# Last turn of an attention stage: five of eight sequences' products on GpSimd, three on VectorE

## What was changed

In the last turn alone, sequence 3 is given to GpSimd for both products. Its query is copied from PSUM into SBUF by ScalarE. VectorE makes only sequence 2's products in its second group, and one sum over two sequences still reads both from `own`; the sum of the scores is moved behind the sums of GpSimd's scores. GpSimd makes the fifth score product as its last score product, and the fifth value product ahead of its other four. The probabilities of sequence 3 are written to a fifth slot of `pool_probs` in an instruction of their own, ahead of the other four.

```diff
-            pool_probs = sb("pool_probs", [P, OWN, HEADS, SEQS], scope=b_)
+            pool_probs = sb("pool_probs", [P, OWN + 1, HEADS, SEQS], scope=b_)
...
+                    def fifth_score(i):
+                        pool.wait_ge(q_kept, 1)
+                        pool.wait_ge(own_scored, 2 * i + 2)
+                        pool.tensor_tensor(
+                            own[:, 1, :].rearrange("p (m x) -> p m x", m=SEQS),
+                            qk[:, OWN - 1, 0:D].unsqueeze(1).broadcast_to([P, SEQS, D]),
+                            qk[:, :, D:2 * D], ALU.mult).then_inc(fifth_scored, 1)
+
+                    def fifth_value(i):
+                        pool.wait_ge(probs_ready, i + 1)
+                        pool.tensor_tensor(
+                            own[:, 1, :].rearrange("p (h c m) -> p h c m", h=HEADS, m=SEQS),
+                            pool_probs[:, OWN].unsqueeze(2).broadcast_to([P, HEADS, HD, SEQS]),
+                            vT[i % 2][:].rearrange("p (h c) m -> p h c m", c=HD),
+                            ALU.mult).then_inc(fifth_valued, 1)
...
                         for n in range(2, 4):
                             score_product(i, n)
+                        if i == POS - 1:
+                            fifth_score(i)
...
                         if i + 1 < POS:
                             scales_h2(i + 1, 1)
+                        else:
+                            fifth_value(i)
                         for n in range(4):
                             value_product(i, n)
...
+                        if i == last - 1:
+                            act.wait_ge(own_q_done, POS)
+                            act.activation(qk[:, OWN - 1, 0:D], q_ps[:, OWN - 1, :], ACT.Copy).then_inc(q_kept, 1)
...
+                            if i == POS - 1:
+                                dve.wait_ge(q_kept, 1)
                             dve.wait_ge(s_read, kept(i))
+                        if (i, n) == (POS - 1, 1):
+                            dve.tensor_tensor(
+                                own[:, 0].rearrange("p (m x) -> p m x", m=SEQS),
+                                q_ps[:, l].unsqueeze(1).broadcast_to([P, SEQS, D]),
+                                qk[:, :, D:2 * D], ALU.mult).then_inc(own_scored, 1)
+                            return
...
+                    def shared_scores(i):
+                        dve.wait_ge(own_scored, 2 * i + 2)
+                        dve.wait_ge(fifth_scored, 1)
+                        order_b.link(score_sums(own[:], 2))
...
-                        dve.tensor_tensor(pool_probs[:].rearrange("p l h m -> p (l h) m"),
+                        if i == POS - 1:
+                            at = (OWN - 1) * HEADS
+                            order_b.link(dve.tensor_tensor(
+                                pool_probs[:, OWN], hs[:, at:OWN * HEADS],
+                                wide(scale_p[:, at:OWN * HEADS], SEQS), ALU.mult))
+                        else:
+                            at = OWN * HEADS
+                        dve.tensor_tensor(pool_probs[:, 0:OWN].rearrange("p l h m -> p (l h) m"),
                                           hs[:, OWN * HEADS:], wide(scale_p[:, OWN * HEADS:], SEQS),
                                           ALU.mult).then_inc(probs_ready, 1)
-                        order_b.link(dve.tensor_tensor(own_hs, own_hs,
-                                                       wide(scale_p[:, 0:OWN * HEADS], SEQS), ALU.mult))
+                        order_b.link(dve.tensor_tensor(hs[:, 0:at], hs[:, 0:at],
+                                                       wide(scale_p[:, 0:at], SEQS), ALU.mult))
...
-                        for m in range(2):
+                        for m in range(1 if (i, n) == (POS - 1, 1) else 2):
...
-                        dve.wait_ge(own_valued, 4 * i + 2 * (2 - n))
+                        dve.wait_ge(own_valued, 4 * i + 2 * (2 - n) - (i == POS - 1))
+                        if (i, n) == (POS - 1, 1):
+                            dve.wait_ge(fifth_valued, 1)
...
                         pool_scores(i, 1)
+                        if i == last:
+                            shared_scores(i)
```

More of the change, by code:

```diff
@@ L253, in build @@
             own_q_done, biased = sem("own_queries_done"), sem("bias_rows_made")
+            q_kept, fifth_scored, fifth_valued = (sem("query_kept"), sem("fifth_scored"), sem("fifth_valued"))
             own_scored, own_valued = sem("own_scored"), sem("own_valued")
```

## The program it belongs to

```python
ft = jnp.einsum('lbe,oe->lbo', emb, W) + b          # per token, 8 sequences, 3 * 128
q, k, v = jnp.split(ft.reshape(L, B * N_HEAD, 3 * HEAD_DIM).transpose(1, 0, 2), 3, axis=-1)
scores = jnp.einsum('bld,bmd->blm', q, k) * scaling
mask = scores == 0
scores = jnp.where(mask, -jnp.inf, scores)
attn = jnp.where(mask, 0, jax.nn.softmax(scores, axis=-1))
out = jnp.einsum('blm,bmd->bld', attn, v)
...
h = h + out        # then: layer norm, gate, argmax over 8 experts, the expert's two layers
```

## Baseline

| what | value |
|---|---|
| median of three runs | 540.24 us |
| profiled execution's own time | 540.38 us |
| its span in the trace | 538.6 us |
| busy: PE, DVE, ACT, POOL | 424.6, 415.1, 313.0, 325.1 us |
| GpSimd score products, L484, x24 | 56.2 us busy, 2362 ns each |
| GpSimd value products, L494, x24 | 55.6 us busy, 2355 ns each |
| VectorE score products, L974, x12 | 27.3 us busy, 2276 ns each |

### One profiled run, no edit

How to read it: one execution, slowest core, us unless ns; L and a number is a source line. 1 busy time by engine, 2 the same in 40 slices (tenths; PEclk the granted TensorE clock), 3 DMA queues, 4 the chain that set the end, 5 groups by cost and what they waited for, 6 DMA issues and landing times. The chain is left out here.

```text
span 538.6 us, 10462 instructions
## 1 busy us (share of the span) xinstructions
PE 424.6 (79%) x3107; PEld 396.4 (74%) x3107; DVE 415.1 (77%) x880; ACT 313.0 (58%) x767; POOL 325.1 (60%) x365
## 2 busy tenths in 40 slices
PE   4979999899996897959987985721442499999995
PEld 4979999898796797858786874521332399999994
DVE  6687787456199689998999999999988455656664
ACT  2445766766664665737577577352562277676761
POOL 3644655005397799998989989773625677770000
PEclk9979999999997999998899998655555599999999
DMA  5100070000000010010020020020049367875662
GB/s 159 30 29 30 29 226 1 0 2 1 2 1 0 1 40 2 1 40 1 2 78 1 1 78 2 1 78 0 0 113 249 92 181 193 228 226 174 179 186 88
DMA packets 37316, 36.96 MB, mean 69 GB/s; under 512 B 7228, under 2 KB 26844, under 8 KB 37132
## 3 DMA queue, kind: packets, MB, share of 16 engines
q1 hardware_dynamic: 35612, 32.82, 20.7%
q0 software_dynamic: 1504, 3.08, 2.5%
q10 hardware_dynamic: 144, 0.38, 0.3%
HBM read 27.00 MB, written 9.27 MB: 67 GB/s over the span
## 5 line engine op out<-in xcount | busy, mean ns | idle before, releaser
L1237 PE MATMUL scores_ps<-nT_all 128*128 128x128 f32 x576 | 75.7, 284 | 8.5 <-ACT values L671 6.8
L1237 PEld LDWEIGHTS scores_ps<-nT_all 128*128 128x128 f32 x576 | 72.4, 200 | 10.8 <-ACT values L671 7.4
L1246 PE MATMUL pv_ps<-n_aug,expo 128*128 128x129 f32 x576 | 76.8, 285 | 2.1 <-ACT pv_sb L617 2.0
L1246 PEld LDWEIGHTS pv_ps<-n_aug,expo 128*128 128x128 f32 x576 | 72.3, 201 | 3.2 <-issue 1.9
L484 POOL TENSOR_TENSOR pool_products<-queries_keys 128x1024 f32<-128x1024 f32 x24 | 56.2, 2362 | 12.1 <-ACT values L677 9.4
L494 POOL TENSOR_TENSOR pool_products<-pool_probs,values 128x1024 f32<-128x1024 f32 x24 | 55.6, 2355 | 8.4 <-DVE pool_probs L1006 8.4
L1578 PE MATMUL hT_ps<-xT_sorted,w_now 128*128 x432 | 58.5, 280 | 0.7 <-ACT w_now L1637 0.7
L1588 PE MATMUL y_ps<-w_now,hidden_T 128*128 128x128 f32 x432 | 57.4, 276 | 1.1 <-DVE y_bias L1759 1.0
L1539 POOL DMA_INDIRECT h_all<-expert_rows,source x47 | 47.2, 1005 | 17.0 <-issue 9.7
L608 ACT ACTIVATE expo<-scores_ps,shift_col 128x384 f32<-128x384 f32 x96 | 52.7, 574 | 6.3 <-PE scores_ps L1237 4.1
L1578 PEld LDWEIGHTS hT_ps<-xT_sorted,w_now 128*128 128x128 f32 x432 | 53.9, 196 | 1.0 <-issue 1.0
(11 more groups left out here) (227 smaller groups left out, 1030.9 us busy)
## 6 DMA issues: line engine op xcount, KB each, us to landing
w_now<-w SPq DMA_DIRECT2D x54, 256.0 KB
expert_rows<-h_all SPq DMA_DIRECT2D x6, 512.0 KB, 3.8
out<-y SPq DMA_DIRECT2D x46, 64.0 KB
x_in<-xT SPq DMA_DIRECT2D x7, 375.0 KB, 2.9
h_rows<-h SPq DMA_DIRECT2D x5, 512.0 KB, 3.3
w_sb<-w SPq DMA_DIRECT2D x1, 2048.0 KB, 8.7
h_all<-expert_rows,source POOLq DMA_INDIRECT x47
tokw_sb<-tok_w SPq DMA_DIRECT2D x3, 192.0 KB, 3.9
```

The source lines that it names most:

```text
L1237: last = pe.matmul(bank[:, m * P:(m + 1) * P], nT_all[:, l, at:at + P], nT_all[:, l, j * P:(j + 1) * P], start=True, stop=True)
L1246: last = pe.matmul(pv_ps[:, 0:D + 1], expo[l % 2][:, m, :], n_aug[:, l, m, :], start=(m == 0), stop=(m == POS - 1))
```

## A guess before measuring

VectorE was taken to bound the kernel in the last turn; 1.15 + 1.21 + 0.1 - 0.25 - 0.4 = 1.8 us, of which 1.7 taken, so 540.24 - 1.7 = 538.5 us, between 537.8 and 539.5.

## On the chip

Run time stayed within half a per cent, down by 0.25%.

| kernel | median | runs | range |
|---|---|---|---|
| before | 540.24 us | 9 | 539.45 to 541.32 |
| changed | 538.84 us | 9 | 538.14 to 540.11 |

The ratio is 0.9975 with a 95% interval of 0.9965 to 0.9985, so the change saves 0.8 to 1.9 us of 540.24. The forecast was 538.5 us, 1.7 us less.

The account below looks back on a forecast made before the run.

Parts of the forecast that it names:

- The main cause: Last turn: VectorE, almost without a gap from 352 to 403 us, bounds the kernel; shortening its order there shortens the kernel.
- The scores: VectorE's score product in the last turn: half of 2.29 us leaves, 1.15 us gained, with no wait for GpSimd's fifth.
- The values: VectorE's value products in the last turn: one leaves, 1.21 us; waiting for GpSimd's fifth product costs 0.4 us.
- the added instruction: Ahead of the pool's probabilities: one 64-wide VectorE instruction costs 0.25 us, while the remaining own one gets 0.1 us shorter.
- The sum: All terms of the last turn: 1.15 + 1.21 + 0.1 - 0.25 - 0.4 = 1.8 us gained, of which 1.7 taken.
- GpSimd's longer order: GpSimd's other four value products end near 385.9 us, before VectorE asks for the last after 389; delay hidden.
- The 389: Time in us after which VectorE asks for GpSimd's last value product, worked as 387.46 + 2.25 before, less the gain.
- The routing behind it: Chain over four engines after the last turn's products; should move along unshortened; 1.7 of 1.8 us taken for it.
- The strongest objection: Expert stage: TensorE's clock rises 3 us later against first matmuls, returning about 1.5 us; near 540.3 us; within 0.2% 0.13, slower 0.03.

## Review

### Why the prediction was right in sign and near in size

The change was made in halves, undone, and tried with a longer turn. Both the kernel before and the changed one were also run with TensorE kept busy ahead of the experts by matmuls whose results nobody reads. All eight traces, cut at two instants of VectorE (its first score product of the last turn, its first instruction of the expert stage), us:

| kernel | before the turn | the turn | behind it | first expert matmul to first second-layer matmul |
|---|---|---|---|---|
| before | 352.57 | 53.07 | 132.96 | 4.45 |
| changed | 351.46 | 51.27 | 134.37 | 5.71 |
| fifth score product alone | 352.67 | 51.75 | 133.58 | 5.17 |
| fifth value product alone | 352.27 | 52.60 | 133.73 | 5.40 |
| before, TensorE kept busy | 352.15 | 53.07 | 133.18 | 2.90 |
| changed, TensorE kept busy | 352.50 | 51.26 | 132.84 | 2.90 |
| products back on VectorE from SBUF | 352.43 | 55.58 | 134.29 | 5.76 |
| before, three products repeated | 351.70 | 60.06 | 134.44 | 5.70 |

**The main cause, and what was forecast of it.** The forecast said that VectorE's order bounds the last turn and that what leaves it leaves the kernel. The first half held: in the changed kernel's turn VectorE has two waits, 0.50 us for GpSimd and 2.63 us ahead of the expert stage, and the second is there before as well. The turn became 1.80 us shorter, 53.07 to 51.27 us, because VectorE makes one sequence's score product and value product fewer, and the kernel became 1.40 us faster (538.84 against 540.24 us, ratio 0.9965 to 0.9985, which is 0.8 to 1.9 us). So the second half held for at least most of it. The two halves alone shorten the turn by 1.32 and 0.47 us, which add up to it. With three products of VectorE added to the turn (6.99 us) the time rose by 6.93 us. TensorE is not as idle there as the description of the kernel before has it (its digits in the last two slices of the turn are 4), but what it does are the routing's small matmuls, between which it waits itself.

**The scores: 1.15 us forecast, 1.33 us found.** Half a product was to give 1.15 us and gave 1.19 (from the start of the second group's product to the start of what follows it, 2.33 us before and 1.14 changed). Another 0.13 us comes from the sum that was moved behind GpSimd's two sums: the pair of sums now gives way after 4.36 us (359.48 to 363.84) instead of 4.49 (364.11 to 368.60). The forecast left that out.

**The values: 0.66 us forecast, 0.48 us found.** Forecast were 1.21 us of product, less 0.15 us net for the added instruction and less 0.4 us of waiting. Found: 1.17 us of product, 0.19 us net for the instruction, and 0.50 us of waiting for GpSimd's fifth product. The wait is also there when only the value product is moved (0.49 us), so it is GpSimd's 2.34 us against VectorE's 1.22 us and has nothing to do with the scores. It eats two fifths of what the value product brings.

**The sum.** The scores came out 0.18 us better than forecast and the values 0.18 us worse, so that the turn's 1.80 us against the sum's 1.8 is closer than its terms were. That part is luck.

**GpSimd's longer order stays hidden.** Forecast: its last value product ends near 385.9 us, VectorE asks after 389. In a trace that ran 1.11 us ahead by the turn's start it ended at 384.6 and was asked for at 388.04. (The 389 is right, but not by the forecast's working, as 387.46 + 2.25 less the gain is 387.9: before, the last sum starts at 390.95 us, and less 1.8 that is 389.15.) The only new wait in the turn is the one above.

**The routing behind it moves along.** 20.15 against 20.16 us. The 0.1 us that the forecast held back for it was not lost there; it brought the forecast nearer to the measured time for a reason that did not hold.

**The 0.4 us between 1.80 and 1.40.** The strongest objection was that TensorE's clock could rise later against the experts' first matmuls, which would end near 540.3 us. The kernel didn't end there, but the profiled pair shows just that: the rise from 0.50 to 1.00 lies between 431 and 432 us in both traces, though the changed kernel's first expert matmul came 2.96 us earlier, and 1.26 us of that lead is gone by the first second-layer matmul (5.71 - 4.45). It does not look like a price of starting earlier: kernels that start this work at 425.6, 427.3, 427.8, 430.9 and 434.5 us show 5.71, 5.17, 5.40, 5.76 and 5.70 us, with no slope, and it is the profiled execution of before, with 4.45 us, that stands apart. The Trainium skill, "TensorE: Matmul & The Clock Gate", Part 1: The HAM clock gate, says that the activity window is free-running, so the point of transition depends on where in it the first matmul lands; by that rule the rise is not tied to the work's start, which these traces agree with (4.45 to 5.76 us). With TensorE kept busy beforehand and the clock at 1.00 both kernels show 2.90 us, and their spans differ by 1.8 us, the turn's difference. Their medians (539.81 and 538.31 us) are 1.50 us apart, by their ratios to the kernel before it is 1.9 us, and no run here has an interval narrow enough to part 1.4 from 1.8. So the 0.4 us can be scatter, and the longer turn, which counted in full, speaks for that. But a second reading is left. By their ratios all kernels made from the changed program without added matmuls are slower than their turns say: the changed one by 0.4 us, the one with only the score product moved by 0.7, the one with only the value product moved by 0.4, and the one with the products back on VectorE by 0.7. The longer turn, which is the kernel before with three instructions more, is not. None of these differences is larger than what its interval leaves to each side (0.5 to 0.8 us), but a small fixed cost of the new program outside the turn would look like this, and no run here tests it.

**What also scatters.** The stretch ahead of the turn, in which no kernel here alters more than one copy on ScalarE, lasts 351.46 to 352.67 us, so one profiled pair can be 1.2 us apart for that alone. It is not the program: the changed kernel shows 351.46 us and, with matmuls added only behind the turn, 352.50. The 1.2 us are two thirds of the turn's 1.80.

**Placement.** A rival was that the new program's layout brought the gain. With all of it in place and the two products made by VectorE the time is 543.96 us, so nothing stayed; but this kernel is no clean undoing. Its two products read both operands from SBUF and took 3.36 and 1.44 us in place of 1.22, 2.4 us more. Its turn of 55.58 us less that is an estimate of 53.2 us, next to 53.07 before: the new layout shortened nothing of the turn.

### What to carry to other kernels

Where one engine's order is without gaps, price a move by that engine's instructions and then ask of each moved result when its reader wants it: here the score product was wanted 2 us after it was ready and came free, the value product 0.5 us before and gave back two fifths. For effects of a microsecond cut both traces at the same two instructions and compare the pieces; the whole span mixes in what the clock did elsewhere. Filling matmuls raised TensorE's clock, but the kernel before gained nothing by them (ratio 0.9989 to 1.0008), as its first expert matmul came 1.95 us later in the stage: look at how many instructions a filling becomes, and when it ends.

### What the runs showed of the hardware that was not expected

VectorE's product with both operands in SBUF took 3.36 us while GpSimd ran a product, against 1.22 us for the same product with one operand in PSUM. This is from the kernel in which the two moved products were put back on VectorE with the operands that GpSimd had read. The score product started at 358.23 us, the GpSimd product under way ended at 360.51, and VectorE's ended 1.08 us later, at 361.59: it looks as if it waited for GpSimd's instruction. The value product started at 379.32 us and took 1.44 us, and there GpSimd paid too: its product that started at 379.6 us took 3.32 us in place of 2.33, so that its four took 10.21 us in place of 9.22. Both fit the reading that the two engines' products ran one after the other; these are two cases, and the reading is argued from their times. Where VectorE's product has one operand in PSUM it is not slowed: in the kernel with three products repeated, its score product of 2048 elements took 2.29 us beside a busy GpSimd and 2.29 us at 363.33 us, with GpSimd idle. GpSimd's products beside it took 2.34 to 2.39 us each in the kernel before. The Trainium skill, "GPSIMD Engine Reference", section 8, Key points, says that GpSimd shares its SBUF interfaces with VectorE and that contention arises with VectorE instructions that have two SBUF inputs; these rows agree, and show prices of 2.1 us for VectorE's first product and 1.0 us for one of GpSimd's. The changed kernel is free of it because only GpSimd reads the copied query.

TensorE's clock could be raised before the dense work: in the changed kernel with matmuls added from 404.33 us on, whose results nobody reads, its granted clock is 0.53 over 402 to 408 us and 1.00 over 408 to 412 us, and it stays there through the first expert matmuls.
